# A rebuilt setup stage in a fused audio-tower kernel: load order, vectors as rows, shift sums on VectorE

## What was changed

- wq and wk (and the DCT by channel) are loaded ahead of the samples of block 0; wv is loaded later than before.
- The vectors `ln_g`, `ln_b`, `bq`, `bk`, `bv` are loaded as rows and transposed on TensorE, where they were loaded element by element into columns.
- `shifted_bias` has one f32 matmul for each group of outputs, against a column of ones; the four channel tiles are multiplied and added before that on VectorE (`weighted_sum`, four operations for each weight). The output bias is done in the same way.
- The sums of wq and wk are made after the frames of block 0, and used between the features of block 0. `w_l` lies in the buffers of the frames' halves (`xt_l`, `xt_h`), so the raw weights stay intact until then.
- The order of the setup is points, wq, wk, frames. The folding of the frames of block 0 is shared between GpSimd (tiles 0 and 2) and VectorE (tiles 1 and 3); the copies of minus `pscale` move from VectorE to GpSimd.

```diff
+                points_sum = sb("points_shift_sum", [P, 2 * POINTS], f32, first_sum)
...
+                qk_sum = sb("wq_wk_shift_sums", [P, 2, C], f32, next_sums)
...
-            w_l = sb("w_scaled_low", [P, 2, CC, C], f32r, setup)
+            sb("below_raw", [P, 2, CC, C], f32, setup)
...
-            v_bias_b = sb("v_bias_b", [P, CC, P], f32, setup)
+            ones_f = sb("ones_f32", [P, P], f32, setup)
+            w_sum = sb("shift_sum", [P, C], f32, setup)
...
+        w_l = (xt_l, xt_h)
...
+            sp.dma_start(raw_dt[:, :, :, :].rearrange("p a b n -> p (a b n)"), dct_in[:, 0:2 * HOP]).then_inc(dt_in_s, 16)
+            for n, w in enumerate((wq, wk)):
+                sp.dma_start(raw_s[:, n, :, :].rearrange("p (two c) n -> p two c n", two=2), by_channel(w))\
+                    .then_inc(w_in_s[n], 16)
+            sp.dma_start(dsum[:, :], dct_in[:, 4 * HOP:5 * HOP]).then_inc(dsum_in_s, 16)
...
             load_samples(0, True)
-            sp.dma_start(dsum[:, :], dct_in[:, 4 * HOP:5 * HOP]).then_inc(dsum_in_s, 16)
-            for n, w in enumerate((wq, wk)):
-                sp.dma_start(raw_s[:, n, :, :].rearrange("p (two c) n -> p two c n", two=2), by_channel(w))\
-                    .then_inc(w_in_s, 16)
+            for n, src in enumerate((bqp, bkp)):
+                sp.dma_start(bias_p[0:POINTS, n:n + 1], points_by_parity(src.rearrange("(a p) -> a p", a=1)),
+                             allow_slow_non_contiguous=True).then_inc(point_bias_in_s, 16)
+            sp.dma_start(ps_c[:, :], pscale.rearrange("(p a) -> p a", a=1),
+                         allow_slow_non_contiguous=True).then_inc(bias_in_s, 16)
             sp.dma_start(raw_dct[:, :, :, :].rearrange("p a b n -> p (a b n)"), dct_in[:, 2 * HOP:4 * HOP]).then_inc(dct_in_s, 16)
...
-            sp.dma_start(raw_v[:, :, :].rearrange("p (two c) n -> p two c n", two=2), by_channel(wv)).then_inc(wv_in_s, 16)
...
+            sp.dma_start(raw_v[:, :, :].rearrange("p (two c) n -> p two c n", two=2), by_channel(wv)).then_inc(wv_in_s, 16)
             load_samples(1, False)
+            sp.wait_ge(gain_put, 2)
+            sp.wait_ge(vec_put, 2)
             sp.dma_start(raw_o[:, :, :], wo.rearrange("(c p) n -> p c n", p=P)).then_inc(wo_in_s, 16)
...
+            pool.wait_ge(ps_in_s, 16)
+            pool.tensor_scalar(neg_ps[:, :], ps_b[:, :], -1.0, 0.0, ALU.mult, ALU.add).then_inc(neg_d, 1)
+            pool.wait_ge(neg_d, 1)
+            for parity, src in enumerate(FIXED):
+                pool.tensor_copy(v[src:src + POINT, :, :],
+                                 neg_ps[src:src + POINT, parity::2].unsqueeze(2).to_broadcast([POINT, T, C]))\
+                    .then_inc(fixed_src, 1)
+            pool.wait_ge(fixed_src, 2)
...
             z_scale(0)
-            for t in range(T):
+            for t in (0, 2):
                 fold_tile(0, t, True)
...
-            act.dma_start(ps_c[:, :], pscale.rearrange("(p a) -> p a", a=1),
-                          allow_slow_non_contiguous=True).then_inc(bias_in_s, 16)
-            for dst, src in ((gain, ln_g), (shift_c, ln_b)):
-                for two in range(2):
-                    act.dma_start(dst[:, 2 * two:2 * two + 2], src.rearrange("(c p two) -> two p c", two=2, p=P)[two, :, :],
-                                  allow_slow_non_contiguous=True).then_inc(gain_in_s, 16)
+            for n, src in enumerate((ln_g, ln_b)):
+                act.dma_start(gain_rows[2 * n:2 * n + 2, :], src.rearrange("(c n) -> c n", c=2)).then_inc(gain_in_s, 16)
             for n, w in enumerate((wqp, wkp)):
                 act.dma_start(raw_p[:, :, n * POINTS:(n + 1) * POINTS].rearrange("p (two c) n -> p two c n", two=2),
                               by_channel(w)).then_inc(wp_in_s, 16)
-            act.dma_start(raw_dt[:, :, :, :].rearrange("p a b n -> p (a b n)"), dct_in[:, 0:2 * HOP]).then_inc(dt_in_s, 16)
-            for n, src in enumerate((bqp, bkp)):
-                act.dma_start(bias_p[0:POINTS, n:n + 1], points_by_parity(src.rearrange("(a p) -> a p", a=1)),
-                              allow_slow_non_contiguous=True).then_inc(vec_in_s, 16)
-            for dst, src in ((bias_s[:, 0:PAIRS], bq), (bias_s[:, PAIRS:2 * PAIRS], bk), (v_bias[:, :], bv)):
-                act.dma_start(dst, src.rearrange("(c p) -> p c", p=P),
-                              allow_slow_non_contiguous=True).then_inc(vec_in_s, 16)
+            for n, src in enumerate((bq, bk, bv)):
+                act.dma_start(vec_rows[CC * n:CC * (n + 1), :], src.rearrange("(c p) -> c p", p=P)).then_inc(vec_in_s, 16)
+            act.wait_ge(dt_in_s, 16)
+            act.activation(dt_h[:, :, :, :], raw_dt[:, :, :, :], ACT.Copy).then_inc(dt_high, 1)
...
+            for n in range(2):
+                act.wait_ge(w_in_s[n], 16)
+                for j in range(CC):
+                    weight_high(n, j)
+                for u in range(n * CC, (n + 1) * CC):
+                    folded_high(u)
+
+            act.wait_ge(sum_d, CC)
+            act.wait_ge(w_low, CC)
             for t in range(T):
-                square(0, t)
-            for u in range(CC):
-                folded_high(u)
-            act.wait_ge(w_in_s, 2 * 16)
-            for j in range(CC):
-                weight_high(0, j)
-            for u in range(CC, 2 * CC):
-                folded_high(u)
+                folded_high(2 * CC + t)
+                if t >= 1:
+                    square(0, t - 1)
+            square(0, T - 1)
             for t in range(T):
                 frames_high(0, t)
-            for j in range(CC):
-                weight_high(1, j)
-            for u in range(2 * CC, 3 * CC):
-                folded_high(u)
             act.wait_ge(dct_in_s, 16)
...
+            def weighted_sum(n, weight, factor):
+
+                dst = sum_of(n)
+                dve.tensor_scalar(dst, weight[:, 0, :], factor[:, 0:1], None, ALU.mult).then_inc(sum_d, 1)
+                for j in range(1, CC):
+                    dve.wait_ge(sum_d, CC * n + j)
+                    dve.scalar_tensor_tensor(out=dst, in0=weight[:, j, :], scalar=factor[:, j:j + 1], in1=dst,
+                                             op0=ALU.mult, op1=ALU.add).then_inc(sum_d, 1)
+
+
+            weighted_sum(0, points_w[:, :, 0:2 * POINTS], shift_c)
+            dve.wait_ge(vec_t, 1)
+            dve.tensor_copy(bias_s[:, :], tr[1][:, 0:2 * CC]).then_inc(vec_put, 1)
+            dve.tensor_copy(v_bias[:, :], tr[1][:, 2 * CC:3 * CC]).then_inc(vec_put, 1)
...
+            def first_fold(t):
+
+                dve.wait_ge(scaled, t + 1)
+                if t >= 2:
+                    dve.wait_ge(frames_t, t - 1)
+                back = xc[:, t, HOP - 1:HALF - 1:-1]
+                dve.tensor_tensor(fold[:, t % 2, 0, :], xc[:, t, 0:HALF], back, ALU.add).then_inc(folded_first, 1)
+                dve.tensor_tensor(fold[:, t % 2, 1, :], xc[:, t, 0:HALF], back, ALU.subtract).then_inc(folded_first, 1)
...
+            for j in range(CC):
+                weight_low(0, j)
             for u in range(CC):
                 folded_weight_low(u)
-            dve.wait_ge(bw_mm, 2)
             for j in range(CC):
-                weight_low(0, j)
-            scale_rows(0)
+                weight_low(1, j)
             for u in range(CC, 2 * CC):
                 folded_weight_low(u)
-            for t in range(T):
-                frames_low(0, t)
-            dve.wait_ge(bw_mm, 3)
-            for j in range(CC):
-                weight_low(1, j)
+            centre(0, True)
             for u in range(2 * CC, 3 * CC):
                 folded_weight_low(u)
-
-            dve.wait_ge(vec_in_s, 5 * 16)
+            dve.wait_ge(bw_mm, 1)
+            dve.wait_ge(point_bias_in_s, 2 * 16)
             dve.tensor_scalar(ps2[0:POINTS, :], bw[0:POINTS, BW_PS:BW_PS + 1], 2.0, None, ALU.mult).then_inc(bias_step, 1)
             dve.tensor_tensor(bias_p[0:POINTS, :], bias_p[0:POINTS, :], bw[0:POINTS, BW_POINTS:BW_POINTS + 2], ALU.add)\
                 .then_inc(bias_step, 1)
-            dve.tensor_tensor(bias_s[:, :], bias_s[:, :], bw[:, BW_SCALAR:BW_SCALAR + 2 * PAIRS], ALU.add)\
+            dve.wait_ge(bias_step, 2)
+            dve.tensor_tensor(bias_dot[0:POINTS, :], bias_p[0:POINTS, 0:1], ps2[0:POINTS, :], ALU.mult)\
+                .then_inc(bias_step, 1)
+            scale_rows(0)
+            first_fold(1)
+            frames_low(0, 0)
+            frames_low(0, 1)
+            first_fold(3)
+            frames_low(0, 2)
+            frames_low(0, 3)
+
+            for n in range(2):
+                dve.wait_ge(wf_mm, CC)
+                weighted_sum(1 + n, raw_s[:, n, :, :], shift_c)
+            dve.wait_ge(bw_mm, 2)
+            dve.wait_ge(vec_put, 2)
+            dve.tensor_tensor(bias_s[:, 0:PAIRS], bias_s[:, 0:PAIRS], bw[:, BW_SCALAR:BW_SCALAR + PAIRS], ALU.add)\
                 .then_inc(bias_step, 1)
             dve.wait_ge(bias_step, 4)
```

(143 more changed lines are left out.)

8 lines of the change are left out of this document (1 added, 7 removed).

## The program it belongs to

```python
h = einsum('bfh,kh->bfk', frames, D)                  # DCT, 512 x 512
x = layernorm(layernorm(h)) * ln_g + ln_b
q_s, k_s, v_s = x @ wq + bq, x @ wk + bk, x @ wv + bv # 512 x 512 each
q_p, k_p = x @ wqp + bqp, x @ wkp + bkp               # 512 x 96 each
logits = q_s.k_s * d**-0.5 - |q_p - k_p|**2 * pscale
h = h + softmax(logits) @ v_s @ wo + bo
h = h + expert_of_row(layernorm(h))                   # 8 experts, 512 x 512
```

## The kernel as it stood

| what | us |
|---|---|
| median of 3 runs | 1373.12 |
| lowest and highest run | 1372.94 and 1382.12 |
| the profiled execution's own time | 1381.79 |
| its span in the profile | 1380.0 |
| TensorE (PE) busy | 1304.4 (95%) |
| VectorE (DVE) busy | 723.4 (52%) |
| ScalarE (ACT) busy | 516.4 (37%) |
| GpSimd (POOL) busy | 467.5 (34%) |

### Profiler output for the unedited kernel

The page is one execution under the profiler, slowest core; times in us unless marked ns, Lnnn a source line. Parts: engine busy times, 40 slices in busy tenths (PEclk is TensorE's granted clock), DMA queues, the critical chain, the costliest instruction groups (busy, mean ns, idle before and its releaser), DMA issues.

```text
span 1380.0 us, 32123 instructions
## 1 busy us (share of the span) xinstructions
PE 1304.4 (95%) x12066; PEld 1061.7 (77%) x12067; DVE 723.4 (52%) x1677; ACT 516.4 (37%) x876; POOL 467.5 (34%) x703
## 2 busy tenths in 40 slices
PE   3799989999999999999999999999999869999997
PEld 3687777778888787878888887878787757777775
DVE  4436454647465655646474656546463765344343
ACT  3442424242424343342425243442424343333332
POOL 3111313232323322332323233232322445555554
PEclk9799999999999999999999999999999998999999
DMA  9330515060504133140504042241204554444443
GB/s 203 64 53 10 58 28 76 10 72 25 62 31 53 48 35 58 25 81 10 76 23 60 33 50 53 31 63 22 52 15 88 180 139 131 135 142 150 142 145 97
DMA packets 52051, 97.61 MB, mean 71 GB/s; under 512 B 13772, under 2 KB 14172, under 8 KB 52010
## 3 DMA queue, kind: packets, MB, share of 16 engines
q1 hardware_dynamic: 34290, 60.21, 24.4%
q0 software_dynamic: 13616, 35.89, 8.9%
q10 hardware_dynamic: 4104, 0.93, 0.6%
HBM read 50.00 MB, written 35.85 MB: 62 GB/s over the span
## 4 chain that ended last, share of the span: by engine, by line
PE 77%; DMA 9%; issue 6%; DVE 3%; ACT 1%; ACTq 1%; SPq 1%; POOL 1%; POOLq 0%; DVEq 0%
PE qk_out L1367 40%; PE row_out L1367 28%; DMA gathered<-h_rows,index_now 6%; PE scores L1485 3%; DMA k_features<-v 2%; PE scores L1521 1%; PE transposed L1521 1%; DVE prob_t L1280 1%; PE scores L1408 1%; ACT z_t_high L833 1%; PE qk_out L1385 1%; PE transposed L1385 1%; DMA out<-prob_t,index_now 1%; ACTq L666 1%; DVE z_t_low L1272 1%
## 5 line engine op out<-in xcount | busy, mean ns | idle before, releaser
L1367 PE MATMUL qk_out<-frames_t_high,wqk_high 128*128 128x512 f32 (+1 forms) x640 | 254.9, 398 | 1.4 <-DVE wqk_low L949 1.4
L1367 PE MATMUL qk_out<-frames_t_high,wqk_low 128*128 128x512 f32 (+1 forms) x640 | 252.9, 395 | 0.0
L1367 PE MATMUL qk_out<-frames_t_low,wqk_high 128*128 128x512 f32 (+1 forms) x640 | 252.1, 394 | 0.0
L1367 PE MATMUL row_out<-w_ffn_halves,z_t_high 128*128 x568 | 185.4, 408 | 20.8 <-DVE z_t_low L1272 16.6
L1367 PEld LDWEIGHTS row_out<-w_ffn_halves,z_t_high 128*128 128x128 f32 x568 | 104.2, 191 | 50.7 <-issue 31.3
L1367 PEld LDWEIGHTS qk_out<-frames_t_high,wqk_low 128*128 128x128 f32 (+1 forms) x640 | 117.2, 183 | 31.8
L1367 PEld LDWEIGHTS qk_out<-frames_t_high,wqk_high 128*128 128x128 f32 (+1 forms) x640 | 117.3, 183 | 31.5 <-DVE wqk_low L949 1.8
L1367 PEld LDWEIGHTS qk_out<-frames_t_low,wqk_high 128*128 128x128 f32 (+1 forms) x640 | 117.6, 184 | 30.9
L533 POOL TENSOR_TENSOR prob<-prob,prob_scale 128x256 f32<-128x256 f32 x64 | 39.5, 617 | 280.8 <-DVE prob_scale L1048 280.8
L826 ACT ACTIVATE prob<-gathered 128x512 f32<-128x512 f32 x71 | 57.6, 815 | 160.5 <-DMA gathered<-h_rows,index_now 160.5
L1272 DVE TENSOR_TENSOR z_t_low<-qk_out,z_t_high 128x512 fp32r<-128x512 f32 x71 | 49.0, 690 | 129.8 <-ACT z_t_high L833 129.8
(11 more groups left out here) (246 smaller groups left out, 2602.8 us busy)
## 6 DMA issues: line engine op xcount, KB each, us to landing
h_rows<-h SPq DMA_DIRECT2D x64, 258.0 KB, 2.5
samples<-in_x SPq DMA_DIRECT2D x64, 128.0 KB
w_ffn_halves<-in_L_ffn_W SPq DMA_DIRECT2D x8, 1024.0 KB, 7.5
samples<-in_x SPq DMA_DIRECT2D x64, 120.0 KB
q_features<-v SPq DMA_DIRECT2D x66, 96.0 KB
k_features<-v SPq DMA_DIRECT2D x66, 96.0 KB
gathered<-h_rows,index_now POOLq DMA_INDIRECT x71, 3.4
out<-prob_t,index_now POOLq DMA_INDIRECT x71, 2.9
```

The lines of the kernel that those rows point to most:

```text
L1367: last = pe.matmul(out_ap, w, m, start=start and n == 1, stop=stop and n == 3 * len(pairs), skip_group_check=not (start and stop))
```

## Timing with the edit

Change in run time: -0.83%.

The changed kernel took 1363.45 us (median of 7 runs, 1361.77 to 1367.75), the kernel before 1373.89 us in the same runs (median of 7). The ratio is 0.9917, with a 95% interval of 0.9891 to 0.9942: 0.8% faster, where 1.3% was forecast. The profiled execution after took 1363.45 us itself, with a span of 1361.6 us. The profiled execution of before was one of its longer ones (1381.79 us), and that excess lies behind the stages that the change touches: from the first values of block 0 to the end it took 1264.8 us, and 1256.1 to 1258.7 us in every other profile here. Against the changed kernel 3.2 us of the excess are spent in the blocks, and 4.5 us in the expert stage. So the two traces are compared in the setup stage and block 0 alone.

A forecast was written before the change was run, and what follows sets the result against it. TensorE was taken to bound the kernel from block 0's first features, a chain of waits through setup before that. 11.4 + 2.75 + 3 + 5.2 - 1.8 - 1.5 - 1 = 18 us saved, so 1355 us, between 1348 and 1364.

The forecast's parts named there:

- The sums and the halves behind them: Ahead of the first features: shift sums of 11.4 us and VectorE's halves of wk, 2.75 us, leave the chain of waits.
- Vectors as rows: Setup loads: rows replace loads of single elements in ScalarE's queue, so the point weights are ready an estimated 3 us earlier.
- The exposed tail of the frames: Setup: centring, scaling and folding of frames now stand behind both weights on VectorE; their exposed tail costs 1.5 us.
- Block 0, from the first features to the first values: Inside block 0: 5.2 us go, 1.8 us come for biases, and 1 us is allowed for VectorE's sums.
- The cheaper sums of wv and output bias: Block 0: sums of 3.54 us and output bias of 3.43 us keep about 1.8 us together, so 5.2 us go.
- the biases of q and k: Block 0: 16 added matmuls between the features, at 3.54/32 us each, cost 1.8 us.
- nearly all of it is hidden; I allow 1 us: VectorE's twenty operations for the sums, 13.8 us, run almost wholly beside the features; 1 us is exposed.
- Late samples: Rival: samples queued behind wq and wk land 8 us late, VectorE holds up frames, sums and evictions; 1377 us.

## Looking back

### Why the prediction was right in direction and too large in size

The prediction was 18 us saved, 1355 us, with a range of 1348 to 1364; 10.4 us were saved, and 1363.45 us is at the edge of the range, 0.55 us inside it. The gain of 0.8% fell in the class "within 1%", to which a chance of 0.21 had been given, and not in "faster by over 1%" with its 0.75.

**The main cause.** The kernel became faster because three quarters of the one-column f32 matmuls of the shift sums left TensorE. Two runs show it from both sides. With the old kernel untouched except that each sum has one of its four matmuls (the rest left out), the time falls by 10.7 us, ratio 0.9912 (0.9881 to 0.9943): as much as the whole change, 0.9917. With the new kernel and all its reordering, but the sums of wq, wk, wv and wo on TensorE again, the ratio is 1.003 (1.0009 to 1.0051): nothing gained. A third run puts like beside like: the new kernel with three quarters of VectorE's sums left out too has 0.9893 (0.9858 to 0.9927), which overlaps the 0.9912 of the old order with cut sums. The two are 2.6 us apart, and the output bias, which only the new kernel makes with one matmul in place of four, is 2.6 us shorter there (0.86 in place of 3.43 us). So beyond the cheaper sums nothing is left for new order, loads and rows that is clear of the noise. The old order with its sums on VectorE was not run. That the reordering was needed to make room for them there is argued, not shown.

**The sums and the halves behind them (predicted 11.4 + 2.75 us): the sums did leave the chain, but the terms around them were off.** The prediction counted the length of the sums and the VectorE halves of wk. In the old kernel the stretches behind the sums of q and of k also ran at half clock, and the same halves of wq (2.75 us at 34.00 us) stood in the chain. The windows of before (length, then busy time and count of PE, PEld, DVE, ACT, POOL; PEclk, DMA share, GB/s) around the sums of k (47.96 to 52.66 us) and the folding of wk behind them:

```profile
48.00:50.00 2.00, 2.00 (x20) 2.00 (x19) 0.69 (x1) 2.00 (x4) 0.00 (x0) 0.99 0.00 0
50.00:52.60 2.60, 2.60 (x13) 2.57 (x13) 0.00 (x0) 1.04 (x2) 0.00 (x0) 0.50 0.01 3
...
55.40:60.60 5.20, 5.12 (x13) 4.07 (x14) 0.72 (x2) 0.60 (x1) 0.00 (x0) 0.54 0.00 0
```

The first 12 matmuls of the folding took 5.19 us there and 4.38 us for wq, and 2.96 us for wq in the new order at full clock. The clock loss is not the sums' alone: with the sums cut to a quarter in the old order, these 12 matmuls still took 5.24 us for wq and 5.44 us for wk, behind waits of TensorE for VectorE's halves. Of the bare matmul: the sums of wv, 16 matmuls with two records each in the profile, took 3.54 us, 111 ns for a record, with one moving column. The Trainium skill ("TensorE: Matmul & The Clock Gate", section "LDWEIGHTS (loading the stationary operand)") puts a weight load at the stationary operand's columns over 1.2, which would be an estimated 107 ns for 128 columns. The trace agrees, with 111 ns for a record, and with the weight loads (PEld) busy in all of the 3.50 us from 70.60 to 74.10 us. That fits a cost which is the weight load and not the column, so fewer of them is the way to make the sums cheap: a quarter of the matmuls, eight for wq and wk together, took 1.68 us where 32 took 8.62 us, these in part at half clock.

**Vectors as rows (predicted 3 us): wrong.** ScalarE's 6.31 us in the issue of a load looked like the bound, but it ended at 16.29 us, and in the new kernel ScalarE waits for the load of wkp until 17.05 us anyway. The point weights were begun at 17.58 us before and 17.05 after, 0.5 us. Folding did start 3.8 us earlier (24.93 to 21.10 us), as the points' sum (2.73 us, already counted) and the halves of the DCT (1.15 us) left the chain. The Trainium skill ("DMA: Bandwidth & Descriptors", section "Rules for kernel authors") says that a load whose last dimension is strided becomes one descriptor for each element, and advises rearranging it. The trace agrees on the count: the five vectors have 2,560 elements, and the packets under 512 B of the whole kernel fell by 2,656, from 13,772 to 11,116. Here the time did not hang on them.

**The exposed tail of the frames (predicted 1.5 us): too small, and not priced apart.** With the frames behind both weights, 18.7 us pass from the end of the folding of wq (32.02 us) to the first features, and TensorE folds wk in about 6 of them. In the old order the frames were made beside the sums. From the end of the folding of wq to the first features it is 20.91 us before and 18.68 after, 2.2 us saved, where the terms for that part give 4.70 + 2.75 - 1.5 = 5.95: the tail was sized 3.7 us too small.

The run-up as a whole came out near, 15.65 us predicted (11.4 + 2.75 + 3 - 1.5) and 14.1 measured, and that is luck. Up to the end of the folding of the points 3.7 us were saved (30.05 to 26.32 us) where 5.7 were forecast. From there to the end of the folding of wq it was 8.1 us (13.84 to 5.70 us) where 3.9 were forecast, since the halves of wq and 1.4 us of clock left the chain too. Behind that it was 2.2 in place of 5.95. Terms that were left out made up for terms that were too large.

**Block 0, from the first features to the first values (predicted 5.2 - 1.8 - 1 = 2.4 us saved): the step that failed.** It cost 3.4 us instead (53.75 us after, 50.38 before), and this 5.8 us is most of the miss. The cheaper sums of wv and output bias came as priced (5.3 us saved), and so did the biases of q and k (1.7 us added). The step "nearly all of it is hidden; I allow 1 us", for VectorE's sums, was wrong. VectorE had idle time enough, but its list put the sums of wv and wo ahead of the centring that ScalarE's list needs before the eviction that TensorE waits for: 4.1 us of wait. With the sum of wo moved behind the centring, and nothing else, that wait is 1.3 us, and from the biases of q and k to the values it is 4.65 us less; with three quarters of VectorE's sums left out, 1.8 us and 4.6 us. (Of both gains 1.55 us is the clock behind the wait; it had fallen at that place in the old kernel too, so it is no part of the loss against it.) The other part is 2.4 us in the first features, which ran at a mean granted clock of 0.68 after the idle tail (8.16 us in place of 5.80).

**Late samples (the way to the other side): did not happen.** VectorE reached the centring at 33.28 us and did not wait for samples; loading them first again, with all else as changed, gave a ratio of 0.9891 (0.9862 to 0.992), no measurable difference.

Left open: the clocked times of the two runs that shorten block 0 do not separate from the changed kernel at this noise; their gain is shown in the traces alone.

### What to carry to other kernels

Price a small operation on the bottleneck engine by its count, not its columns, and look at the granted clock behind it. When work moves to an engine that is half idle, idle share says little: read that engine's list and ask who waits for what stands behind the new work; here a move of four operations behind another group was worth 4.65 us in the trace. And when two orders are compared, compare them with the cheaper operation in both: much of the diff is reordering, and with the costly sums kept on TensorE it gained nothing.

### What the runs showed of the hardware

The granted clock fell to 0.50 while TensorE was busy without a gap with one-column f32 matmuls: with the sums back on TensorE at their new places, 24 full-width matmuls were followed by 10.1 us of the sums, which began at 1.00, went through 0.67 (64 to 66 us) and ended at 0.50, and the full-width features behind them began at 0.50. In the old kernel the clock fell within its 4.7 us of sums for k too, from 0.99 to 0.50; ahead of these TensorE had been busy for only 2.21 of 4.10 us, so that case does not separate the sums from the gaps.

The landing of one early load among many (wkp) moved by 5.2 us between five executions with the same load order (14.4 to 19.6 us), and the first features with it, 33.7 to 34.6 us behind it each time. A change of a few microseconds in such a run-up has to be read from that landing on, not from zero.
